# Edge loop of a graph layer on one core: a sixth row buffer, another order of filters on TensorE and softplus on ScalarE, the q0 table by a transfer

## The chip, the cores and the metric

The kernel runs on one core of a Trainium2 chip. The core has five engines that run side by side, each through its own queue of instructions in order: TensorE (PE in the rows, with PEld for its weight loads), VectorE (DVE), ScalarE (ACT), GpSimd (POOL) and SyncE (SP, which here only issues transfers). They meet at semaphores. The metric is the time of one execution on the device, in microseconds (us), as the median of several runs.

## What is computed

A graph layer and a feed-forward layer over 1250 nodes of 512 features. The change touches only the work on the 40000 edges, each with a source node, a receiver node, 32 attributes and four spherical components. The core of it:

```python
pd0 = p0[edge_dst]
ip1 = jnp.einsum('eum,eum->eu', p1[edge_dst], p1[edge_src]) / 3.0
s0 = jnp.concatenate([pd0, pd0, ip1], axis=-1)
...
w = ssp(edge_attr @ W_f1) @ W_f2 * (ssp(s0 @ W_s1) @ W_s2)
w1, w2, w3, w4 = jnp.split(w, 4, axis=-1)
x0e, x1e = split_irreps(x[edge_src])
out0 = w1 * x0e * sh0[:, None] + w4 * (jnp.einsum('eum,em->eu', x1e, sh1) / jnp.sqrt(3.0))
out1 = w2[:, :, None] * x0e[:, :, None] * sh1[:, None, :] + w3[:, :, None] * x1e * sh0[:, None, None]
out = jax.ops.segment_sum(edge_feat, edge_dst, num_segments=old_x.shape[0])
```

`ssp` is softplus less log 2. `p` and `x` are linear maps of the nodes, made once before the edge work.

## The kernel before

The program has three parts: `prepare` (node tables, and the edges sorted by receiver into ten groups of 125 nodes), `edges`, and `ffn`. `edges` handles 166 steps of 256 edges, written out one after another. All names below are those of one step s; the suffix t is one of its two halves of 128 edges, which lie on the 128 partitions.

Each engine has a `body` that is repeated per step, and it works on several steps at once, shifted against each other: while VectorE ends step i, TensorE is at the hidden layer of step i + 3, and rows are gathered for step i + 4. The path of one step through the engines is:

- SyncE loads the record of 256 edges, `rec` (L549). GpSimd gathers the source nodes' rows from memory into `rows`, two transfers a step (L562), into one of five buffers. `gather` waits until `u` and `term`, the last readers of the buffer on VectorE and ScalarE, are done, and it stands on GpSimd behind `vectors` (L571), the two products v3.
- ScalarE makes one-hots of the receivers, `oh` (L762, L766); TensorE transposes them and the attributes into `ps_tr` (L795, L797); ScalarE copies these to `ohT` and `recT` (L751, L752) and copies the piece `q0s` of the group's table `tab` in fast memory (L753), whose group number it loads into a register first.
- TensorE's `receivers` multiplies `ohT` with the table (L807); VectorE multiplies by the gathered rows, `prod` (L604), and adds halves, `pair` (L652). TensorE's `inner` transposes and sums these into `ps_hi` (L816, L817); ScalarE copies them to `ipT` (L744); TensorE's `hidden` takes `recT`, `q0s` and `ipT` (L827, L830, L832).
- ScalarE computes softplus in three dependent operations, Abs, Exp, Ln, on `soft` (L709, L712, L714). VectorE completes it to `ssp` (L626), ScalarE rounds it to `zc` (L720), VectorE makes `z` (L619, `split`, the first instruction of VectorE's body). `z` has one buffer: `split` waits until the filters of the step before have read it.
- TensorE's `filters` makes `ps_f` and `ps_s` of each half (L842, L845). ScalarE copies `ps_f` to `fs` (L727, L729), and VectorE's `weights` multiplies them to `w` (L597). `ps_f` has one buffer.
- ScalarE makes six `term` pieces per step of the rows (L737). VectorE adds them (`dot1` L633, `dot2` L638), makes `u`, `w4` and the features `feat` (L646 to L672). TensorE's `sums` adds the features by one-hot (L854), first half at the end of its body and second half at the beginning of the next. VectorE's `total` adds this to `acc` (L613).

The order of each engine's work is the order of the calls in its `body`. Nothing else sets it.

Of the kernel before, what the change touches and what calls it, by code (L numbers as in the profile page):

```python
# [17 lines left out]
F32 = mybir.dt.float32  # L18
# [428 lines left out]
def edges(nc, keep, scratch):  # L447
# [3 lines left out]
    U, R = 5, 10  # L451
    BODY = 10
    FIRST, LAST = -8, STEPS
    HEAD = 5
    BODIES = (STEPS - 10 - HEAD) // BODY
    UNROLLED = True
    with ExitStack() as ctx:
# [11 lines left out]
        rows = [sb(f"rows{k}", [128, 2, ROW]) for k in range(U)]  # L469
# [28 lines left out]
        rec_landed = [sem(f"rec_landed{k}") for k in range(R)]  # L498
        rows_landed = [sem(f"rows_landed{k}") for k in range(U)]
        names = ("rows_set off_ready oh_ready tr_done recT_ready ohT_ready q0_ready a_ready prod_ready pair_ready ip_ps "  # L500
# [5 lines left out]
        def at(r, i):  # L506
            return i if r is None else r * BODY + i

        def exists(r, i):
            return r is not None or 0 <= i < STEPS  # L510

        def slot5(i):
            return i % U

        def slot2(i):
            return i % 2

        def slot10(i):
            return i % R

        def round5(r, i):
            return i // U if r is None else r * (BODY // U) + i // U

        def round10(r, i):
            return i // R if r is None else r + i // R

        def iterations(eng, body):
            if UNROLLED:
                for i in range(FIRST, LAST + 1):
                    body(None, i)  # L530
                return
            for i in range(FIRST, HEAD):
                body(None, i)
            with eng.Fori(0, BODIES) as r:
                for i in range(HEAD, HEAD + BODY):
                    body(r, i)
            for i in range(HEAD + BODIES * BODY, LAST + 1):
                body(None, i)

        def group_of(eng, r, i):  # L540
            return eng.value_load(keep["step_group"][0:1, bass.ds(at(r, i), 1)], min_val=0, max_val=G - 1)

        @block.sync
        def _(sp):
            def body(r, i):
                if exists(r, i + 8):
                    s = at(r, i + 8)
                    wait(sp, S["out1_done"], 2 * (s - R + 1))
                    sp.dma_start(rec[slot10(i + 8)][:, :, :],  # L549
                                 scratch["sorted"][bass.ds(s * STEP, STEP), :].rearrange("(t p) r -> p t r", p=128)  # L550
                                 ).then_inc(rec_landed[slot10(i + 8)], 16)
            iterations(sp, body)

        @block.gpsimd
        def _(pool):
            def gather(r, i):
                k = slot5(i)
                pool.wait_ge(rec_landed[slot10(i)], 16 * (round10(r, i) + 1))
                wait(pool, S["u_ready"], at(r, i) - U + 1)
                wait(pool, S["term_ready"], 6 * (at(r, i) - U + 1))  # L560
                for t in range(2):
                    pool.indirect_dma_start(  # L562
                        out=rows[k][:, t, :], out_offset=None, in_=scratch["rows"],
                        in_offset=bass.IndirectOffsetOnAxis(ap=rec[slot10(i)][:, t, B_ID:B_ID + 1].bitcast(I32), axis=0)
                    ).then_inc(rows_landed[k], 16)

            def vectors(r, i, t):
                s, k = at(r, i), slot5(i)
# [12 lines left out]
            iterations(pool, body)  # L581

        @block.vector
        def _(dve):
# [5 lines left out]
            def weights(r, i):  # L590
                s = at(r, i)
# [7 lines left out]
            def products(r, i):  # L599
                s, k = at(r, i), slot5(i)  # L600
                dve.wait_ge(rows_landed[k], 32 * (round5(r, i) + 1))
# [5 lines left out]
            def total(r, i):  # L607
                s = at(r, i)
                g = group_of(dve, r, i)
# [5 lines left out]
            def split(r, i):  # L615
                s = at(r, i)
# [5 lines left out]
            def softplus(r, i):  # L622
                s = at(r, i)
# [5 lines left out]
            def dot1(r, i):  # L629
                s = at(r, i)  # L630
                term_k = term[slot2(i)]
# [3 lines left out]
            def dot2(r, i):  # L635
                s = at(r, i)
                dve.wait_ge(S["dot1_ready"], s + 1)
                dve.tensor_tensor(dot[:, 1, :, :], dot[:, 0, :, :], term[slot2(i)][:, 2, :, :], ALU.add  # L638
                                  ).then_inc(S["dot2_ready"], 1)

            def scalars(r, i):
                s, k = at(r, i), slot5(i)
# [5 lines left out]
            def halves(r, i):  # L648
                s = at(r, i)
# [5 lines left out]
            def fourth(r, i):  # L655
                s = at(r, i)
# [3 lines left out]
            def feat0(r, i):  # L660
                s = at(r, i)
# [3 lines left out]
            def outputs(r, i, t):  # L665
                s, c = at(r, i), slot10(i)
# [9 lines left out]
            def body(r, i):  # L676
                if exists(r, i + 1):
                    split(r, i + 1)
                if exists(r, i):
                    weights(r, i)  # L680
                if exists(r, i + 3):
                    products(r, i + 3)
                if exists(r, i - 1):
                    total(r, i - 1)
                if exists(r, i + 2):
                    softplus(r, i + 2)
                if exists(r, i):
                    dot1(r, i)
                if exists(r, i + 3):
                    halves(r, i + 3)  # L690
                if exists(r, i):
                    dot2(r, i)
                    scalars(r, i)
                    fourth(r, i)
                    outputs(r, i, 0)
                    feat0(r, i)
                    outputs(r, i, 1)
            iterations(dve, body)

        @block.scalar  # L700
        def _(act):
# [3 lines left out]
            def softplus(r, i):  # L705
                s = at(r, i)
# [9 lines left out]
            def rounded(r, i):  # L716
                s = at(r, i)
# [4 lines left out]
            def filters(r, i, t):  # L722
                s, c = at(r, i), slot10(i)
# [7 lines left out]
            def terms(r, i):  # L731
                s, k, c = at(r, i), slot5(i), slot10(i)
                act.wait_ge(rows_landed[k], 32 * (round5(r, i) + 1))
                wait(act, S["dot2_ready"], s - 1)
                for t in range(2):
                    for m in range(3):
                        act.activation(term[slot2(i)][:, m, t, :], rows[k][:, t, (4 + m) * MUL:(5 + m) * MUL], ACT.Copy,  # L737
                                       scale=rec[c][:, t, SH + 1 + m:SH + 2 + m]).then_inc(S["term_ready"], 1)

            def inner(r, i):  # L740
                s = at(r, i)
# [4 lines left out]
            def transposed(r, i):  # L746
                s, k = at(r, i), slot5(i)
                g = group_of(act, r, i)
# [8 lines left out]
            def onehots(r, i):  # L757
                s, c = at(r, i), slot10(i)
                act.wait_ge(rec_landed[c], 16 * (round10(r, i) + 1))
# [8 lines left out]
            def body(r, i):  # L768
# [4 lines left out]
                if exists(r, i + 2):  # L773
# [9 lines left out]
                if exists(r, i + 3):  # L783
# [711 lines left out]
```

## Time and profile before

| | us |
|---|---|
| median of 3 runs | 2645.0 (2644.27 to 2646.21) |
| the profiled execution | 2646.54 |
| its span in the trace | 2644.7 |
| edge loop, first to last start of L619 | 570.9 to 1834.2 |

| engine | busy in the span | share |
|---|---|---|
| TensorE | 1962.7 | 74% |
| VectorE | 1752.1 | 66% |
| ScalarE | 1605.4 | 61% |
| GpSimd | 1142.2 | 43% |

The profile is of one execution. Busy time counts work of an engine, not its waits or register instructions. The edge loop takes nearly half of the span; before it the tables are made and the edges sorted, after it runs the feed-forward layer, where TensorE is the busy one. In 700 to 1600 us the loop is in its steady state and TensorE's granted clock is 1.00 of full. A row of the timeline gives the start in us, the duration in us, the engine, the line and the operation with what it writes and reads; "x3" merges three of a kind in a row, and the bracket tells how long the engine was idle before it and what it then waited for. Ends of matmuls are modelled.

### The profile page before, as it was taken

Reading aid. Unit: us, or ns where it says so; the run is one execution under the profiler, and the core shown is the slowest. Engines: PE = TensorE matmul, PEld = TensorE weight load, DVE = VectorE, ACT = ScalarE, POOL = GpSimd, SP = SyncE. Lnnn points to the kernel's source line nnn. Section 1 sums busy time; section 2 is a strip of 40 time slices with the busy share of each in tenths; the row PEclk is TensorE's granted clock in tenths of the full one; section 3 lists DMA queues with packets and bytes.
Section 4 is the critical chain, followed back from the end, with each engine's and each line's share of the span. In section 5 each row is a group of like instructions: output and inputs, shape, how many; then the busy total and the mean of one; then the engine's idle time right before and its main releaser. Section 6 shows DMA issues by size and latency. Waiting matters only on the chain. (4 is left out here: it accounts for less than half of the span.)

```text
span 2644.7 us, 39784 instructions
## 1 busy us (share of the span) xinstructions
PE 1962.7 (74%) x10602; PEld 1409.5 (53%) x10602; DVE 1752.1 (66%) x3966; ACT 1605.4 (61%) x4263; POOL 1142.2 (43%) x1049
## 2 busy tenths in 40 slices
PE   0076000059999999999999999998819999999992
PEld 0055000035555555555555555554718999999992
DVE  4322000039999999999999999998426666666663
ACT  0044000059999989999999999996105555555551
POOL 3577777745555555555555555553030000000003
PEclk9966555569999999999999999998559999999996
DMA  5233111134344444434434444342337666656644
GB/s 199 81 57 57 32 28 25 28 94 126 123 131 122 127 124 125 131 121 128 130 118 132 122 126 131 123 126 70 138 109 254 211 211 202 202 200 211 210 156 125
DMA packets 141304, 341.35 MB, mean 129 GB/s; under 512 B 76195, under 2 KB 82727, under 8 KB 140375
## 3 DMA queue, kind: packets, MB, share of 16 engines
q0 software_dynamic: 45760, 169.07, 21.8%
q1 hardware_dynamic: 86747, 155.84, 18.2%
q10 hardware_dynamic: 8630, 14.55, 1.7%
q8 instruction: 64, 1.05, 0.2%
q14 instruction: 103, 0.84, 0.1%
HBM read 290.23 MB, written 42.53 MB: 126 GB/s over the span
## 5 line engine op out<-in xcount | busy, mean ns | idle before, releaser
L571 POOL TENSOR_TENSOR v<-rows,w 128x384 f32<-128x384 f32 x332 | 327.0, 1006 | 515.0 <-DVE w L597 515.0
L230 POOL DMA_INDIRECT sorted_recs<-stage,stage_pos x320 | 386.8, 1209 | 152.9 <-issue 128.3
L1398 PE MATMUL ps_h<-xT,w 128*128 128x256 f32 x3264 | 413.6, 283 | 5.4 <-DVE w L1337 5.4
L1398 PEld LDWEIGHTS ps_h<-xT,w 128*128 128x128 f32 x3264 | 407.9, 191 | 16.6 <-issue 5.3
L562 POOL DMA_INDIRECT rows<-node_rows,rec x332 | 371.8, 1120 | 84.9 <-issue 57.8
L854 PE MATMUL ps_sum<-feat,oh 128*125 128x512 f32 x664 | 317.3, 601 | 6.0 <-DVE feat L663 6.0
L737 ACT ACTIVATE term<-rows,rec 128x128 f32<-128x128 f32 x996 | 307.2, 390 | 0.0
L1261 POOL DMA_INDIRECT acc<-y_slots,slot x20 | 25.0, 1251 | 638.4 <-ACTq L1179 632.7
L795 PE MATMUL ps_tr<-ident,oh 128*125 128x128 f32 x332 | 81.2, 327 | 295.4 <-ACT oh L766 294.3
L672 DVE SCALAR_TENSOR_TENSOR feat<-u,rec,v 128x128 f32<-128x128 f32 x996 | 287.7, 341 | 0.0
L842 PE MATMUL ps_f<-w,z 64*128 64x512 f32 x664 | 242.5, 444 | 3.1 <-issue 2.8
L845 PE MATMUL ps_s<-w,z 64*128 64x512 f32 x664 | 244.2, 447 | 0.0
L795 PEld LDWEIGHTS ps_tr<-ident,oh 128*125 128x125 f32 x332 | 49.6, 188 | 356.4 <-issue 356.2
L1302 ACT ACTIVATE gate<-ps_h,raw 128x256 f32<-128x256 f32 x136 | 64.4, 474 | 250.6 <-PE ps_h L1398 250.6
L1415 PE MATMUL ps_y<-w,act_a 128*128 128x512 f32 x816 | 214.4, 398 | 0.0
L597 DVE TENSOR_TENSOR w<-ps_s,fs 128x512 f32<-128x512 f32 x332 | 212.0, 678 | 0.0
L604 DVE TENSOR_TENSOR prod<-ps_a,rows 128x768 f32<-128x768 f32 x166 | 158.2, 953 | 68.8 <-DMA rows<-node_rows,rec 55.2
L587 DVE MEMSET is_lo<- 32x1 f32 x4 | 0.2, 59 | 288.5 <-PEq L58 288.3
L842 PEld LDWEIGHTS ps_f<-w,z 64*128 64x128 f32 x664 | 98.2, 185 | 171.3 <-issue 171.3
L727 ACT ACTIVATE fs<-ps_f,rec 128x256 f32<-128x256 f32 x332 | 157.2, 474 | 43.5 <-PE ps_f L842 22.1
L827 PE MATMUL ps_hi<-recT,wf 32*128 32x256 f32 x332 | 111.0, 414 | 93.8 <-ACT ipT L744 93.8
L854 PEld LDWEIGHTS ps_sum<-feat,oh 128*125 128x125 f32 x664 | 125.1, 189 | 100.1 <-issue 89.1
(223 smaller groups left out, 4396.1 us busy)
## 6 DMA issues: line engine op xcount, KB each, us to landing
raw<-in_wc SPq DMA_DIRECT2D x136, 769.0 KB, 4.4
x_slots<-zero_slots SPq DMA_DIRECT2D x17, 512.0 KB, 6.1
xs_tile<-x_slots SPq DMA_DIRECT2D x17, 512.0 KB
y_slots<-y ACTq DMA_DIRECT2D x17, 512.0 KB, 3.4
sorted_recs<-zero_fill SPq DMA_DIRECT2D x4, 1577.0 KB, 16.4
rec<-sorted_recs SPq DMA_DIRECT2D x166, 38.0 KB, 2.3
stage<-rec_all SPq DMA_DIRECT2D x40, 148.4 KB
rows<-node_rows,rec POOLq DMA_INDIRECT x332, 4.6
```

Source lines behind the costliest of these rows:

```text
L230: pool.indirect_dma_start(out=scratch["sorted"], out_offset=bass.IndirectOffsetOnAxis(ap=stage_pos[i][:, c:c + 1], axis=0), in_=stage[i][: ...
L562: pool.indirect_dma_start(out=rows[k][:, t, :], out_offset=None, in_=scratch["rows"], in_offset=bass.IndirectOffsetOnAxis(ap=rec[slot10(i) ...
L571: pool.tensor_tensor(v3[:, t, :, :], rows[k][:, t, 4 * MUL:ROW].rearrange("p (m u) -> p m u", m=3), w[:, t, MUL:2 * MUL].unsqueeze(1).to_b ...
L597: dve.tensor_tensor(w[:, t, :], ps_s[:, t, :], fs[:, t, :], ALU.mult).then_inc(S["w_ready"], 1)
L604: dve.tensor_tensor(prod[:, :, :], ps_a[:, :, 0:3 * MUL], rows[k][:, :, 0:3 * MUL], ALU.mult).then_inc(S["prod_ready"], 1)
L672: ins = dve.scalar_tensor_tensor(feat[:, t, (1 + m) * MUL:(2 + m) * MUL], u[:, t, 1, :], rec[c][:, t, SH + 1 + m:SH + 2 + m], v3[:, t, m, ...
L737: act.activation(term[slot2(i)][:, m, t, :], rows[k][:, t, (4 + m) * MUL:(5 + m) * MUL], ACT.Copy, scale=rec[c][:, t, SH + 1 + m:SH + 2 + ...
L842: f = pe.matmul(ps_f[:, :], z[0:64, t, :], keep["w2"][0:64, h, :], start=(h == 0), stop=(h == 1))
L845: ins = pe.matmul(ps_s[:, t, :], z[64:128, t, :], keep["w2"][64:128, h, :], start=(h == 0), stop=(h == 1))
L854: pe.matmul(ps_sum[:, :], oh[c][:, t, :], feat[:, t, :], start=(t == 0), stop=(t == 1)).then_inc(S["tile_summed"], 1)
L1398: ins = pe.matmul(ps_h[f % 4][:, h, :], w1[f % 4][:, i, at:at + 128], xT[k][:, x, c, :], start=(c == 0 and i == x), stop=(c == 3 and i == LO))
L1415: ins = pe.matmul(ps_y[j][:, :], act_a[f % 4][:, i, j * 128:(j + 1) * 128], w2[f][:, v, :], start=False, stop=(f == FC - 1 and i == LO))
```

## The change

Four things, all in `edges`. The helper functions that turned a loop number into a step number go; the steps are written out as before, so this alone emits the same.

1. `rows` has six buffers (V = 6). GpSimd gathers for step s + 5, not s + 4, at the same place.
2. On TensorE `inner` of step s + 3 stands ahead of the second `filters` of step s + 1, and `hidden` behind it.
3. On ScalarE `inner` stands ahead of the second `filters` too; `terms` is cut into its two halves, and the softplus chain of step s + 3 stands between them, no longer at the end behind the one-hots.
4. The copy of `q0s` leaves ScalarE. SyncE loads the group number and issues a transfer from `tab` to `q0s`, with semaphores `q0_landed`. The records' semaphores fall from ten to five, with a wait of SyncE for the landing five steps back.

```diff
-    U, R = 5, 10
...
+    U, V, R = 5, 6, 10
...
-        rows = [sb(f"rows{k}", [128, 2, ROW]) for k in range(U)]
+        rows = [sb(f"rows{k}", [128, 2, ROW]) for k in range(V)]
...
-        rec_landed = [sem(f"rec_landed{k}") for k in range(R)]
...
+        rec_landed = [sem(f"rec_landed{k}") for k in range(U)]
+        rows_landed = [sem(f"rows_landed{k}") for k in range(V)]
+        q0_landed = [sem(f"q0_landed{k}") for k in range(U)]
...
+            def records(s):
+                wait(sp, S["out1_done"], 2 * (s - R + 1))
+                wait(sp, rec_landed[s % U], 16 * (s // U))
+                sp.dma_start(rec[s % R][:, :, :],
+                             scratch["sorted"][s * STEP:(s + 1) * STEP, :].rearrange("(t p) r -> p t r", p=128)
+                             ).then_inc(rec_landed[s % U], 16)
+
+            def tables(s):
+                k = s % U
+                g = group_of(sp, s)
+                wait(sp, S["hid_done"], s - U + 1)
+                sp.dma_start(q0s[k][:, :, :].unsqueeze(1).bitcast(F32),
+                             keep["tab"][:, bass.ds(g, 1), :, 3 * MUL:4 * MUL].bitcast(F32)).then_inc(q0_landed[k], 16)
+
+            def body(s):
+                if exists(s + 8):
+                    records(s + 8)
+                if exists(s + 5):
+                    tables(s + 5)
+            iterations(body)
...
-            def gather(r, i):
-                k = slot5(i)
-                pool.wait_ge(rec_landed[slot10(i)], 16 * (round10(r, i) + 1))
-                wait(pool, S["u_ready"], at(r, i) - U + 1)
...
+            def gather(s):
+                k = s % V
+                pool.wait_ge(rec_landed[s % U], 16 * (s // U + 1))
+                wait(pool, S["u_ready"], s - V + 1)
+                wait(pool, S["term_ready"], 6 * (s - V + 1))
...
-            def body(r, i):
-                if exists(r, i):
-                    vectors(r, i, 0)
-                    vectors(r, i, 1)
-                if exists(r, i + 4):
-                    gather(r, i + 4)
-            iterations(pool, body)
+            def body(s):
+                if exists(s):
+                    vectors(s, 0)
+                    vectors(s, 1)
+                if exists(s + 5):
+                    gather(s + 5)
+            iterations(body)
...
-                for t in range(2):
-                    for m in range(3):
...
+                for m in range(3):
+                    act.activation(term[s % 2][:, m, t, :], rows[k][:, t, (4 + m) * MUL:(5 + m) * MUL], ACT.Copy,
+                                   scale=rec[c][:, t, SH + 1 + m:SH + 2 + m]).then_inc(S["term_ready"], 1)
...
-                act.activation(q0s[k][:, :, :].unsqueeze(1),
-                               keep["tab"][:, bass.ds(g, 1), :, 3 * MUL:4 * MUL].bitcast(F32), ACT.Copy
-                               ).then_inc(S["q0_ready"], 1)
-
...
-            def body(r, i):
-                if exists(r, i + 1):
-                    filters(r, i + 1, 0)
-                if exists(r, i + 5):
-                    transposed(r, i + 5)
-                if exists(r, i + 2):
-                    rounded(r, i + 2)
-                if exists(r, i + 1):
-                    filters(r, i + 1, 1)
-                if exists(r, i + 3):
-                    inner(r, i + 3)
-                if exists(r, i + 1):
-                    terms(r, i + 1)
-                if exists(r, i + 6):
-                    onehots(r, i + 6)
-                if exists(r, i + 3):
-                    softplus(r, i + 3)
-            iterations(act, body)
+            def body(s):
+                if exists(s + 1):
+                    filters(s + 1, 0)
+                if exists(s + 5):
+                    transposed(s + 5)
+                if exists(s + 2):
+                    rounded(s + 2)
+                if exists(s + 3):
+                    inner(s + 3)
+                if exists(s + 1):
+                    filters(s + 1, 1)
+                    terms(s + 1, 0)
+                if exists(s + 3):
+                    softplus(s + 3)
+                if exists(s + 1):
+                    terms(s + 1, 1)
+                if exists(s + 6):
+                    onehots(s + 6)
+            iterations(body)
...
-                pe.wait_ge(S["q0_ready"], s + 1)
+                pe.wait_ge(q0_landed[k], 16 * (s // U + 1))
...
-            def body(r, i):
-                if exists(r, i - 1):
-                    sums(r, i - 1, 1)
-                if exists(r, i + 1):
-                    filters(r, i + 1, 0)
-                if exists(r, i + 5):
-                    transposes(r, i + 5)
-                if exists(r, i + 4):
-                    receivers(r, i + 4)
-                if exists(r, i + 1):
-                    filters(r, i + 1, 1)
-                if exists(r, i + 3):
-                    inner(r, i + 3)
-                    hidden(r, i + 3)
-                if exists(r, i):
-                    sums(r, i, 0)
-            iterations(pe, body)
+            def body(s):
+                if exists(s - 1):
+                    sums(s - 1, 1)
+                if exists(s + 1):
+                    filters(s + 1, 0)
+                if exists(s + 5):
+                    transposes(s + 5)
+                if exists(s + 4):
+                    receivers(s + 4)
+                if exists(s + 3):
+                    inner(s + 3)
+                if exists(s + 1):
+                    filters(s + 1, 1)
+                if exists(s + 3):
+                    hidden(s + 3)
+                if exists(s):
+                    sums(s, 0)
+            iterations(body)
```

TensorE, in the middle of the loop, from the matmul that ends `hidden` of one step to the end of `hidden` of the next. `ps_sum` is `sums`, `ps_f` and `ps_s` are `filters`, `ps_a` is `receivers`, `ps_hi` from `pair` and `prod` is `inner`. Before:

```order
L807 MATMUL ps_a<-tab,ohT 128x384
...
L807 MATMUL ps_a<-tab,ohT 128x384 x3
L842 MATMUL ps_f<-w,z 128x512 [waits w_ready,fs_ready,z_ready]
L845 MATMUL ps_s<-w,z 128x512
...
L816 MATMUL ps_hi<-ident,pair 128x128 [waits ssp_ready,pair_ready]
...
L817 MATMUL ps_hi<-ident,prod 128x128
L827 MATMUL ps_hi<-recT,wf 128x256 [waits ip_ready,q0_ready,recT_ready]
...
L832 MATMUL ps_hi<-ipT,ws1c 128x256
```

With the change, the same stretch:

```order
L772 MATMUL ps_a<-tab,ohT 128x384
...
L772 MATMUL ps_a<-tab,ohT 128x384 x3
L780 MATMUL ps_hi<-ident,pair 128x128 [waits ssp_ready,pair_ready]
L781 MATMUL ps_hi<-ident,prod 128x128
...
L805 MATMUL ps_f<-w,z 128x512 [waits w_ready,fs_ready,z_ready]
...
L808 MATMUL ps_s<-w,z 128x512
L791 MATMUL ps_hi<-recT,wf 128x256 [waits ip_ready,q0_landed0,recT_ready]
...
L796 MATMUL ps_hi<-ipT,ws1c 128x256
```

The second pair of filters has moved from ahead of `inner` to between `inner` and `hidden`, and `hidden` now waits for `q0_landed`.

ScalarE, one body, from the copies of the second filters on. Before:

```order
L753 ACTIVATE q0s<-tab 125x256
L720 ACTIVATE zc<-ssp,sign 128x256 [waits z_ready,ssp_ready]
L727 ACTIVATE fs<-ps_f,rec 128x256 [waits f_ps,w_ready]
...
L744 ACTIVATE ipT<-ps_hi 128x256 [waits hid_done,ip_ps]
L737 ACTIVATE term<-rows,rec 128x128 [waits dot2_ready,rows_landed0]
L737 ACTIVATE term<-rows,rec 128x128 x5
L762 ACTIVATE off<-iota,rec 128x125 [waits oh_ready,rec_landed0]
...
L766 ACTIVATE oh<-off 128x250 [waits tile_summed,off_ready]
L709 ACTIVATE soft<-ps_hi 128x256 [waits ssp_ready,hid_done]
L712 ACTIVATE soft<-soft 128x256 [waits abs_ready]
```

With the change:

```order
L690 ACTIVATE zc<-ssp,sign 128x256 [waits z_ready,ssp_ready]
L712 ACTIVATE ipT<-ps_hi 128x256 [waits hid_done,ip_ps]
L697 ACTIVATE fs<-ps_f,rec 128x256 [waits f_ps,w_ready]
...
L706 ACTIVATE term<-rows,rec 128x128 [waits dot2_ready,rows_landed2]
L706 ACTIVATE term<-rows,rec 128x128 x2
L680 ACTIVATE soft<-ps_hi 128x256 [waits ssp_ready,hid_done]
L683 ACTIVATE soft<-soft 128x256 [waits abs_ready]
L685 ACTIVATE soft<-soft,half 128x256 [waits exp_ready]
L706 ACTIVATE term<-rows,rec 128x128 [waits dot2_ready,rows_landed2]
L706 ACTIVATE term<-rows,rec 128x128 x2
L726 ACTIVATE off<-iota,rec 128x125 [waits oh_ready,rec_landed2]
```

The copy to `q0s` is gone; `ipT` stands ahead of the second `fs`; the three operations on `soft`, with their wait for `hid_done`, stand between three and three of `term`, and the one-hots come last.

## Rows read from the trace of the kernel before

**Rows 1.** Source view of line 619: durations in ns, first and last start in us.

```profile
L619 DVE SCALAR_TENSOR_TENSOR z<-ssp,is_lo,zc x166: 467/475/486, 570.9 to 1834.2; 128x256 fp32r<-128x256 f32 x166
```

**Rows 2.** Windows view: PE, PEld, DVE, ACT, POOL busy us (instructions), PEclk, DMA, GB/s.

```profile
700.00:1600.00 900.00, 829.95 (x3984) 492.59 (x3985) 855.96 (x2111) 827.85 (x2462) 496.04 (x469) 1.00 0.41 126
```

**Rows 3.** Waits view, 700 to 1600 us: waiting engine and line, releaser: us, times, longest.

```profile
PE ps_hi L827 <- ACT ipT L744: 66.1, 117, 0.6
DVE prod L604 <- DMA rows<-node_rows,rec: 42.9, 62, 1.4
...
ACT ipT L744 <- PE ps_hi L817: 32.9, 112, 0.4
```

**Rows 4.** Timeline, VectorE, one step without a late gather, one with.

```profile
1000.80 0.48 DVE L619 SCALAR_TENSOR_TENSOR z<-ssp,is_lo,zc 128x256 fp32r<-128x256 f32 x1
...
1003.26 0.68 DVE L613 TENSOR_TENSOR acc<-ps_sum,acc 125x512 f32 x1
...
1004.19 0.42 DVE L633 TENSOR_TENSOR dot<-term 128x256 f32<-128x256 f32 x1
...
1004.52 0.42 DVE L652 TENSOR_TENSOR pair<-prod 128x256 f32<-128x256 f32 x1
...
1008.04 0.48 DVE L619 SCALAR_TENSOR_TENSOR z<-ssp,is_lo,zc 128x256 fp32r<-128x256 f32 x1
...
1010.14 0.96 DVE L604 TENSOR_TENSOR prod<-ps_a,rows 128x768 f32<-128x768 f32 x1 [0.42 <-DMA rows<-node_rows,rec]
```

**Rows 5.** Timeline, TensorE, from one hidden to the next.

```profile
1007.21 0.67 PE L827 MATMUL ps_hi<-recT,wf 32*128 32x256 f32 x2 [0.56 <-ACT ipT L744]
...
1008.58 1.88 PE L854 MATMUL ps_sum<-feat,oh 128*125 128x512 f32 x4
...
1012.39 0.49 PE L842 MATMUL ps_f<-w,z 64*128 64x512 f32 x1
...
1013.06 0.49 PE L816 MATMUL ps_hi<-ident,pair 128*128 128x128 f32 x2
...
1013.83 0.39 PE L817 MATMUL ps_hi<-ident,prod 128*128 128x128 f32 x2
...
1014.78 0.67 PE L827 MATMUL ps_hi<-recT,wf 32*128 32x256 f32 x2 [0.56 <-ACT ipT L744]
...
1015.72 0.60 PE L832 MATMUL ps_hi<-ipT,ws1c 128*128 128x256 f32 x2
```

**Rows 6.** Timeline, ScalarE, one body from Abs to the next one-hots.

```profile
1009.74 0.37 ACT L709 ACTIVATE soft<-ps_hi 128x256 f32<-128x256 f32 x1
...
1010.59 0.51 ACT L714 ACTIVATE soft<-soft,half 128x256 f32<-128x256 f32 x1
...
1011.22 0.47 ACT L727 ACTIVATE fs<-ps_f,rec 128x256 f32<-128x256 f32 x1
...
1012.42 0.40 ACT L753 ACTIVATE q0s<-tab 125x256 fp32r x1
...
1012.72 0.49 ACT L720 ACTIVATE zc<-ssp,sign 128x256 fp32r<-128x256 f32 x1
...
1014.25 0.38 ACT L744 ACTIVATE ipT<-ps_hi 128x256 f32<-128x256 f32 x1 [0.30 <-PE ps_hi L817]
1014.53 1.85 ACT L737 ACTIVATE term<-rows,rec 128x128 f32<-128x128 f32 x6
...
1016.28 0.68 ACT L762 ACTIVATE off<-iota,rec 128x125 f32<-128x125 f32 x2
```

**Rows 7.** Transfer queues (packets, MB, share of 16 engines) and issues, 700 to 1600 us.

```profile
q0 software_dynamic: 18774, 107.66, 37.5%
q1 hardware_dynamic: 31843, 4.56, 3.3%
...
rec<-sorted_recs SPq DMA_DIRECT2D x118, 38.0 KB, 2.3
rows<-node_rows,rec POOLq DMA_INDIRECT x234, 4.5
```

More of the change, by code:

```diff
@@ L504, in edges @@
         block = ctx.enter_context(nc.Block())
[L506 to L541, printed above, removed]
+        def exists(s):
+            return 0 <= s < STEPS
@@ L543, in _, with iterations, group_of @@
+        def iterations(body):
+            for s in range(-8, STEPS + 1):
+                body(s)
+        def group_of(eng, s):
+            return eng.value_load(keep["step_group"][0:1, s:s + 1], min_val=0, max_val=G - 1)
         @block.sync
         def _(sp):
-            def body(r, i):
[L546 to L551, printed above, removed]
@@ L674, in outputs @@
                 ins.then_inc(S["out1_done"], 1)
-            def body(r, i):
-                if exists(r, i + 1):
-                    split(r, i + 1)
-                if exists(r, i):
-                    weights(r, i)
-                if exists(r, i + 3):
-                    products(r, i + 3)
-                if exists(r, i - 1):
-                    total(r, i - 1)
-                if exists(r, i + 2):
-                    softplus(r, i + 2)
-                if exists(r, i):
-                    dot1(r, i)
-                if exists(r, i + 3):
[L690 to L698, printed above, removed]
+            def body(s):
+                if exists(s + 1):
+                    split(s + 1)
+                if exists(s):
+                    weights(s)
+                if exists(s + 3):
+                    products(s + 3)
+                if exists(s - 1):
+                    total(s - 1)
+                if exists(s + 2):
+                    softplus(s + 2)
+                if exists(s):
+                    dot1(s)
+                if exists(s + 3):
+                    halves(s + 3)
+                if exists(s):
+                    dot2(s)
+                    scalars(s)
+                    fourth(s)
+                    outputs(s, 0)
+                    feat0(s)
+                    outputs(s, 1)
+            iterations(body)
         @block.scalar
@@ L703, in _, with softplus @@
             act.wait_ge(S["rows_set"], 8)
-            def softplus(r, i):
-                s = at(r, i)
+            def softplus(s):
                 act.wait_ge(S["hid_done"], s + 1)
@@ L720, in rounded, with filters @@
                 act.activation(zc[:, :], ssp[:, :], ACT.Copy, scale=sign[:, :]).then_inc(S["zc_ready"], 1)
-            def filters(r, i, t):
-                s, c = at(r, i), slot10(i)
+            def filters(s, t):
+                c = s % R
                 n = 2 * s + t
@@ L729, in filters, with terms, inner @@
                 act.activation(fs[:, t, 2 * MUL:4 * MUL], ps_f[:, 2 * MUL:4 * MUL], ACT.Copy).then_inc(S["fs_ready"], 1)
-            def terms(r, i):
-                s, k, c = at(r, i), slot5(i), slot10(i)
-                act.wait_ge(rows_landed[k], 32 * (round5(r, i) + 1))
+            def terms(s, t):
+                k, c = s % V, s % R
+                act.wait_ge(rows_landed[k], 32 * (s // V + 1))
                 wait(act, S["dot2_ready"], s - 1)
-                for t in range(2):
-                    for m in range(3):
[L737 to L741, printed above, removed]
+                for m in range(3):
+                    act.activation(term[s % 2][:, m, t, :], rows[k][:, t, (4 + m) * MUL:(5 + m) * MUL], ACT.Copy,
+                                   scale=rec[c][:, t, SH + 1 + m:SH + 2 + m]).then_inc(S["term_ready"], 1)
+            def inner(s):
                 act.wait_ge(S["ip_ps"], s + 1)
@@ L809, in receivers, with inner @@
                 ins.then_inc(S["a_ready"], 1)
-            def inner(r, i):
-                s = at(r, i)
+            def inner(s):
                 pe.wait_ge(S["pair_ready"], s + 1)
@@ L846, in filters, with sums @@
                 ins.then_inc(S["s_ps"], 1)
-            def sums(r, i, t):
-                s, c = at(r, i), slot10(i)
+            def sums(s, t):
+                c = s % R
                 if t == 0:
```

112 lines of the change are left out of this document (46 added, 66 removed).

## The prediction

> **What bounds the kernel now.** I read the busy time of a stretch first, then the waits of that stretch, then where one step of each engine begins, in the timeline. Only the edge loop matters: its first and last instruction of line 619 start at 570.9 and 1834.2 us [rows 1], so its 165 spacings take 1263.3 us, 7.656 each, and nothing outside it is edited. In the steady 900 us (117.5 steps) VectorE is busy 95%, TensorE 92%, ScalarE 92% [rows 2]. With three engines so near, shares do not name the bound; their waits do.
>
> VectorE has one wait: for a gather, 42.9 us in 62 of 117 steps, at most 1.4 [rows 3]. Without it a step takes 7.24 us (1000.80 to 1008.04 [rows 4]); this is the shortest spacing of line 619, found 51 times in the 165. TensorE has one wait: hidden (L827) waits for ipT, 0.56 in every step, 66.1 us [rows 3]. Its steps are 7.57 apart (1007.21 to 1014.78 [rows 5]), and 112 of its 165 spacings are just that: a floor of its own. The two alternate: VectorE gains 0.33 in a step without a late gather and loses it in the next. TensorE's floor alone makes 165 x 7.57 = 1249 us; late gathers add the other 14. ScalarE waits 32.9 us for inner (L817) [rows 3]; its busy 827.85 us [rows 2] make 7.05 a step.
>
> **Six row buffers.** POOL issues the gather of step s+5 where it issued s+4, behind the same two products and the same u_ready and term_ready values; use comes one step later. A row that came at most 1.4 us late [rows 3] now comes 7.24 - 1.4 = 5.8 us early. VectorE's 0.37 a step goes. Its issue cost on POOL is unchanged and POOL is half idle (496.04 of 900 [rows 2]).
>
> **inner ahead of the second filters on TensorE.** From the rows at 1007.21 to 1014.78 [rows 5]: hidden 1.37 until the sums start, sums 1.88, second filters 0.67 (1012.39 to 1013.06), inner 1.16 (1013.06 to 13.83 + 0.39), then 0.56 for the round over ScalarE (0.03 to its start, 0.53 from its start at 1014.25 [rows 6] to hidden). In the new order the 0.67 of filters lies in that 0.56, so the step is 7.57 - 0.56 = 7.01. Bounds: a whole 0.56 saved, or none where ScalarE takes up ipT late; 0.11 of cover is to spare. TensorE becomes faster than VectorE, and what is late next is VectorE's pair: it ends 4.14 after the step's start (1004.52 + 0.42 - 1000.80 [rows 4]), and inner would stand ready at about that time.
>
> Behind inner there now queue the filters; their results are wanted by VectorE's weights and by the split that overwrites z. Timetable from the split as 0: pair 4.14, inner 4.34 to 5.50, filters to 6.2, hidden to 7.7. The split of the next step at 7.24 is 1.0 behind the filters; the second weights about 2. Both are hidden.
>
> **q0 off ScalarE.** It removes 0.30 of ScalarE's time a step (from L753 to the next start, 1012.42 to 1012.72 [rows 6]) and a register load. ScalarE's work is 7.05 - 0.30 = 6.75. SyncE, which only waits for line 672, takes the load, a wait for hid_done of a step four back (long true) and a transfer of 250 pieces of 512 bytes, 128 KB. It is issued three steps, 21.7 us, ahead of hidden. No such transfer is in the trace; the nearest land in 2.3 us (records) and 4.5 (gathers) [rows 7], so 12 us would still be hidden. Engine time: the records' packets cost 0.033 x 900 x 16 / 31843 = 0.015 us each; bytes cost the gathers 0.375 x 900 x 16 / 107.66 MB = 0.050 us per KB [rows 7]. So the new transfer takes at most 250 x 0.015 + 128 x 0.050 = 10.1 engine-us, 0.63 us on each of 16. A gather can thus land some 0.6 later, of 5.8 spare. I take zero.
>
> The Trainium skill, "DMA: Bandwidth & Descriptors", section Issuing engines are not separate DMA queues, says that transfers from SyncE, ScalarE and GpSimd share the 16 engines and interleave, so the new transfer is not free for the gathers. By that rule the gathers are later as in rival 3, and by the rows the sum is unchanged.
>
> **softplus up on ScalarE.** Abs starts 0.99 after hidden ends (1008.15 + 0.60 is the pattern, seen here as 1015.72 + 0.60 = 1016.32 against 1009.74 + 7.57 = 1017.31 [rows 5, 6]), with terms and one-hots ahead of it. Now it stands between the halves of terms, and ScalarE waits there for hidden. Queued behind: three terms (VectorE's dot1), the one-hots, the next first copies, transposed, rounded and ipT. That closes a loop that did not exist: hidden 1.54, handover 0.03, softplus 1.36 (1009.74 to 1010.59 + 0.51), half the terms 0.88 (1014.53 to 1016.28, halved), one-hots 1.03 (1016.28 to 1017.31), copies and transposed 1.20 (1011.22 to 1012.42), rounded 0.49, ipT to hidden 0.53 [rows 5, 6]. Sum 7.06, under 7.24. The terms end at 7.73 + 1.36 + 0.88 = 10.0, dot1 wants them at 7.24 + 3.39 = 10.63 [rows 4].
>
> A second loop, VectorE and TensorE: acc start to pair end 1.68 (1003.26 to 1004.94 [rows 4]), inner 1.16, filters 0.67, hidden 1.37, sums 1.88 [rows 5] = 6.76, and two handovers. Each is at least the 0.03 seen towards ScalarE and at most 0.37 (1002.89, the sums' end by the pattern of 1008.58 less 7.57 plus 1.88, to acc at 1003.26). So 6.82 to 7.50; I take 0.17 each, 7.10, because 0.37 holds time in which nobody waited.
>
> **Sum.** VectorE's own 7.24 becomes the bound. 165 x (7.656 - 7.24) = 68.6 us. The loop's fill (its first spacings are not near the floor) gives back 1 to 2. The profiled run took 2646.5 with a span of 2644.7, against a median of 2645.0; so its span falls to some 2577.5, and the median to 2645.0 - 67 = 2578.
>
> **Rivals.**
> 1. A new loop takes over: the second loop at its upper end, 7.50, or the ScalarE one a little longer than worked out. For: margins of 0.14 to 0.18 in sums of nine rows. Against: each term is an upper reading. 7.33 to 7.50 gives 2591 to 2619.
> 2. TensorE keeps its 7.57: ScalarE reaches ipT late (it works through rounded ahead of it), or filters between inner and hidden cost what they hide. Then only the late gathers go: 165 x (7.656 - 7.57) = 14, 2631. Against: ScalarE's work falls to 6.75.
> 3. The transfers interleave until gathers land over 5.8 later: then the row wait comes back and the kernel stays near 2645. Against: 0.63 us of engine time a step.
> 4. Slower: ScalarE's waits add up instead of covering each other. It now waits in turn for inner (0.28 a step [rows 3]), for the filters (0.67 + 0.15 - 0.38 = 0.44) and for hidden, with a handover of 0.2 at each of the two new places: 6.75 + 0.28 + 0.44 + 0.4 = 7.87, 165 x 0.21 = 35 more, 2680. It decides from 7.66 on. Against: while it waits for the filters, TensorE is just what it follows; it would have to be 0.6 worse than the loop of 7.06.
>
> **Numbers.** VectorE's floor, 2573 to 2590: 0.68. Rival 1: 0.18. Rival 2: 0.06. Rival 3: 0.03. Rival 4: 0.05. The range takes the first two: from 2573 (68.6 and some 3 for run to run) to 2619. Under 0.2% (5.3 us) a measurement of this kernel cannot tell a change. Faster 0.93, same 0.02, slower 0.05.
>
> **What would show it.** Right: line 604's wait for the gather is gone; the spacings of the split are 7.24 nearly all; VectorE is busy about 99% of the stretch; hidden's wait for ipT is near zero and TensorE's remaining wait stands in front of inner, for pair. ScalarE's waits stand at the first filter copy of the second half and at Abs. Wrong: a VectorE wait for sums, terms, ssp or zc (rival 1), TensorE still 7.57 (2), a row wait (3), idle ScalarE of over 0.6 a step in front of Abs with VectorE waiting for dot1's terms (4). The forecast falls if VectorE's own instructions get longer when they meet TensorE and POOL in another phase.

## The result, and the profile after

The changed kernel takes 2786.94 us (median of 4, 2782.05 to 2791.87) where the kernel before takes 2644.64: a ratio of 1.0537, with an interval of 1.0518 to 1.0557. It is 142 us slower where I had forecast 67 less. The profiled run took 2782.05 with a span of 2780.3.

The source view of VectorE's split, in the changed kernel line 597 (durations in ns, first and last start in us), answers to [rows 1]:

```profile
L597 DVE SCALAR_TENSOR_TENSOR z<-ssp,is_lo,zc x166: 478/484/487, 571.1 to 1968.5; 128x256 fp32r<-128x256 f32 x166
```

The 165 spacings take 1397.4 us, 8.47 each, against 7.656. That is 134.1 of the 135.6 us between the two spans: all but 1.5 of the loss is in the edge loop. The usual spacing is 8.35 to 8.38; the first two (13.61 and 10.90) and five of about 10 us bring the mean to 8.47. The windows view for 700 to 1600 us (columns as in [rows 2]):

```profile
700.00:1600.00 900.00, 759.39 (x3629) 458.06 (x3630) 791.50 (x1924) 718.12 (x2132) 437.99 (x426) 0.99 0.43 130
```

No engine is full any more: VectorE is busy 88%, TensorE 84%, ScalarE 80%, where they were 95, 92 and 92. So the bound is not the work of one engine; the rows below show a loop through several. The waits view of 700 to 1700 us (us in total, times, longest) shows where the engines idle:

```profile
PE ps_tr L760 <- issue: 130.2, 119, 1.1
ACT ipT L712 <- PE ps_hi L781: 128.5, 118, 2.3
...
DVE acc L592 <- PE ps_sum L817: 80.2, 119, 0.7
...
DVE z L597 <- PE ps_s L808: 41.7, 118, 1.9
ACT fs L697 <- PE ps_f L805: 41.1, 118, 0.8
```

Of [rows 3], the wait of VectorE for gathers and that of hidden for ipT are gone, as forecast. But TensorE's transposes (line 760, before line 795) now wait 1.1 us in each of 119 steps, and the view gives no cause ("issue"). And the view has no line for Abs (L680): ScalarE never waits there for hidden. The timeline of TensorE shows one step, from the second filters and hidden (L791) to the next:

```profile
999.16 0.49 PE L805 MATMUL ps_f<-w,z 64*128 64x512 f32 x1
...
999.83 0.69 PE L791 MATMUL ps_hi<-recT,wf 32*128 32x256 f32 x2
...
1004.85 0.46 PE L760 MATMUL ps_tr<-ident,oh 128*125 128x128 f32 x2 [1.08 <-issue]
...
1005.72 0.97 PE L772 MATMUL ps_a<-tab,ohT 125*128 x4 [0.20 <-issue]
...
1006.53 0.38 PE L780 MATMUL ps_hi<-ident,pair 128*128 128x128 f32 x2
...
1007.52 0.49 PE L805 MATMUL ps_f<-w,z 64*128 64x512 f32 x1
...
1008.18 0.69 PE L791 MATMUL ps_hi<-recT,wf 32*128 32x256 f32 x2
```

and that of ScalarE what happens meanwhile:

```profile
999.97 0.47 ACT L697 ACTIVATE fs<-ps_f,rec 128x256 f32<-128x256 f32 x1 [0.33 <-PE ps_f L805]
...
1000.61 0.98 ACT L706 ACTIVATE term<-rows,rec 128x128 f32<-128x128 f32 x3
1001.49 0.38 ACT L680 ACTIVATE soft<-ps_hi 128x256 f32<-128x256 f32 x1
...
1002.76 0.97 ACT L706 ACTIVATE term<-rows,rec 128x128 f32<-128x128 f32 x3
...
1003.63 0.67 ACT L726 ACTIVATE off<-iota,rec 128x125 f32<-128x125 f32 x2
...
1004.34 0.41 ACT L730 ACTIVATE oh<-off 128x250 f32<-128x250 f32 x1
...
1004.66 0.46 ACT L697 ACTIVATE fs<-ps_f,rec 128x256 f32<-128x256 f32 x1
...
1007.62 0.38 ACT L712 ACTIVATE ipT<-ps_hi 128x256 f32<-128x256 f32 x1 [1.02 <-PE ps_hi L781]
```

The last one-hot (L730) ends at 1004.34 + 0.41 = 1004.75, and the transposes start at 1004.85. They take the one-hots of the step that ScalarE's body has just made. Before the change these one-hots stood ahead of softplus; now they stand behind it. So each step's transposes wait for the softplus that stands ahead of their one-hots, and everything behind the transposes on TensorE waits with them. That closes a loop, and two ways lead back from TensorE to softplus:

- Through the second filters and ScalarE's copies of them, which now stand behind ipT: filters to copy 0.81 (999.16 to 999.97), copies to terms 0.64, first half of terms to Abs 0.88, softplus 1.27, second half of terms 0.87, one-hots until the transposes 1.22, to receivers 0.87, to inner 0.81, to the second filters 0.99. The sum is 8.36, the spacing of the two rows of line 805.
- Through hidden: second filters to hidden 0.67 and hidden to Abs 1.66 (999.83 to 1001.49), 2.33 as on the first way. But here nothing was waited for: Abs starts right behind the terms in every step of the steady stretch, with no idle time, and 0.11 after hidden's (modelled) end. Where Abs does wait for hidden (the run with softplus up alone, below), it starts 0.04 after that end.

So the first way is the one that binds, and hidden is some 0.07 us from binding. No run separates the two, and the next experiment opens both.

### The profile page after: what moved, and what is told of

The parts are those of the page before. It is cut to its first block and busy times, and to the rows that moved or that the text cites. A ratio compares the mean times of both kernels' runs of the same rounds, so it can differ in the third digit from the quotient of the medians.

```text
span 2780.3 us, 40103 instructions
## 1 busy us (share of the span) xinstructions
PE 1977.9 (71%) x10602; PEld 1429.2 (51%) x10602; DVE 1769.8 (64%) x3966; ACT 1552.6 (56%) x4097; POOL 1124.1 (40%) x1049
## 5 line engine op out<-in xcount | busy, mean ns | idle before, releaser
L543 POOL DMA_INDIRECT rows<-node_rows,rec x332 | 356.7, 1074 | 84.9 <-issue 57.8
L706 ACT ACTIVATE term<-rows,rec 128x128 f32<-128x128 f32 x996 | 323.7, 392 | 0.0
L772 PE MATMUL ps_a<-tab,ohT 125*128 x664 | 166.8, 374 | 35.6 <-issue 35.1
L592 DVE TENSOR_TENSOR acc<-ps_sum,acc 125x512 f32 x166 | 114.8, 692 | 115.1 <-PE ps_sum L817 115.1
```

The costliest lines, as they stand in the source:

```text
L543: pool.indirect_dma_start(out=rows[k][:, t, :], out_offset=None, in_=scratch["rows"], in_offset=bass.IndirectOffsetOnAxis(ap=rec[s % R][:, ...
L706: act.activation(term[s % 2][:, m, t, :], rows[k][:, t, (4 + m) * MUL:(5 + m) * MUL], ACT.Copy, scale=rec[c][:, t, SH + 1 + m:SH + 2 + m]) ...
L772: ins = pe.matmul(ps_a[:, t, 0:3 * MUL].unsqueeze(1).unsqueeze(1), ohT[k][:, t, :], keep["tab"][:, bass.ds(g, 1), h:h + 1, 0:3 * MUL], sta ...
```

## The experiments

The step given with each is the distance of the first and last split, by 165.

**One-hots early.** The changed kernel with one call moved on ScalarE.

```diff
                 if exists(s + 2):
                     rounded(s + 2)
+                if exists(s + 6):
+                    onehots(s + 6)
...
                 if exists(s + 1):
                     terms(s + 1, 1)
-                if exists(s + 6):
-                    onehots(s + 6)
```

> The changed kernel with one call moved on ScalarE: the one-hots of step s+6 stand behind rounded, ahead of inner, no longer last. Theory (one-hots late): in the changed kernel one step is the loop hidden, softplus, second half of terms, one-hots, transposes, receivers, inner, second filters, hidden: 1.67 + 1.27 + 0.88 + 1.22 + 0.87 + 0.81 + 0.99 + 0.66 = 8.37 us, from its timeline. With the one-hots out of that loop it opens and VectorE's own 7.24 us is the bound: near 2577 us, TensorE's transposes wait for nothing, its wait stands ahead of inner. Rival (the transfer for q0, SyncE's register load or the records' five shared semaphores hold up TensorE's transposes, whose wait the profile gives no cause for): the records' part is untouched, so 2780 to 2790 again.

Measured: 2594.71 us, ratio 0.9814 (0.9786 to 0.9843) to the kernel before; 7.357 a step. One call moved takes 192 us off the changed kernel. It is 1.6 to 2.1% faster than the kernel before; of the other runs below, only the three at 2597 to 2599 are as fast. The windows and waits views for 700 to 1600 us:

```profile
700.00:1600.00 900.00, 860.85 (x4166) 514.84 (x4166) 900.00 (x2207) 818.03 (x2445) 637.90 (x489) 1.00 0.49 149
```

```profile
PE ps_hi L780 <- DVE pair L626: 40.4, 123, 1.3
ACT ipT L712 <- PE ps_hi L781: 14.3, 14, 1.1
```

VectorE is busy the whole 900 us, and the one wait left to TensorE's matmuls is in front of inner, for pair. Abs again waits for nothing. That is the picture that I had forecast for the changed kernel, some 17 us above its number. The rival, that the transfers or semaphores hold the transposes up, falls: they are all still there. Both ways back to softplus led over the late one-hots, so this run shows that their place is the cause, and not which way was the longer.

**Softplus up alone.** The kernel before with this one part.

```diff
                 if exists(r, i + 1):
-                    terms(r, i + 1)
-                if exists(r, i + 6):
-                    onehots(r, i + 6)
+                    terms(r, i + 1, (0,))
                 if exists(r, i + 3):
                     softplus(r, i + 3)
+                if exists(r, i + 1):
+                    terms(r, i + 1, (1,))
+                if exists(r, i + 6):
+                    onehots(r, i + 6)
```

> The kernel before with the softplus chain between the two halves of terms and the one-hots last on ScalarE, nothing else: no transfer for q0, five buffers, TensorE's order as it was. Theory (one-hots behind a softplus that waits for hidden): the loop goes over the one-hots and over ipT too: 1.60 + 1.28 + 0.88 + 1.20 + 0.87 + 0.85 + 0.67 + 1.16 + 0.56 = 9.07 us a step, 2645 + 165 x 1.41 = 2878. Rival (q0's transfer, SyncE or the semaphores are to blame): none of them is in it, so near 2645.

Measured: 2894.16 us in one run, 9.18 a step. This part alone costs more than the whole change, because without the new order on TensorE the round over ipT lies in the loop as well. Waits view, 700 to 1600 us:

```profile
DVE acc L613 <- PE ps_sum L856: 177.7, 98, 2.9
...
PE ps_tr L797 <- issue: 101.7, 99, 1.0
...
ACT soft L709 <- PE ps_hi L834: 82.9, 98, 0.9
```

The same 1.0 us in front of the transposes, and no transfer for q0 in the kernel. Here ScalarE does wait for hidden in front of Abs, 0.85 a step: without inner ahead of the filters the loop closes through ipT and hidden.

**Six buffers alone.** The kernel before with `rows` and `rows_landed` of six and `gather(r, i + 5)`.

> The kernel before with six row buffers and the gather one step earlier, nothing else. Theory: VectorE's wait for gathers vanishes, TensorE's floor of 7.57 us stays: 165 x (7.656 - 7.57) = 14 us less, 2631. Rival (gathers were the bound of VectorE and TensorE only followed them): 7.24 us a step, 2577. Rival that the deeper gather costs: over 2645.

Measured: 2631.35, ratio 0.9939 (0.9918 to 0.996). Source view of the split, and waits view:

```profile
L619 DVE SCALAR_TENSOR_TENSOR z<-ssp,is_lo,zc x166: 471/477/486, 569.3 to 1820.5; 128x256 fp32r<-128x256 f32 x166
```

```profile
PE ps_hi L827 <- ACT ipT L744: 67.2, 119, 0.6
```

1251.2 us for 165 spacings, 7.58; nearly every single one is 7.57 or 7.58. VectorE waits for no gather, and TensorE's 0.56 for ipT is untouched. The mechanism holds, and so do the 14 us within the noise: the two loops differ by 12 us, the medians by 13 to 15.

**Inner up alone.** The kernel before with `inner` ahead of the second `filters` on TensorE and on ScalarE.

```diff
+                if exists(r, i + 3):
+                    inner(r, i + 3)
                 if exists(r, i + 1):
                     filters(r, i + 1, 1)
-                if exists(r, i + 3):
-                    inner(r, i + 3)
```

> The kernel before with inner ahead of the second filters on TensorE and on ScalarE, nothing else. Theory: ScalarE's copies of the second filters now wait for TensorE, and the loop pair, inner, filters, copies, terms, one-hots, softplus, ssp, pair is 0.11 + 1.0 + 0.83 + 0.65 + 1.75 + 1.03 + 1.36 + 1.00 = 7.73 us: VectorE waits for softplus, 2645 + 12 = 2657. Rival (TensorE's 0.56 is gained, as I predicted): late gathers remain the bound, about 7.6, 2625 to 2640.

Measured: 2686.86, ratio 1.0132 (1.0112 to 1.0152), 7.90 a step. Slower, and by more than the expected 12 us. Waits view:

```profile
PE ps_hi L816 <- DVE pair L652: 52.8, 114, 0.5
DVE ssp L626 <- ACT soft L714: 50.1, 107, 0.8
```

VectorE waits for softplus, 50.1 us in 107 steps, and TensorE for pair, which stands behind ssp. These are waits of the expected loop; its size was 0.14 short of the usual spacing of 7.87. The gathers are late in 17 steps only, 5.6 us in all.

**Group load early.** The changed kernel with TensorE's register load ahead of the transposes.

```diff
+                if exists(s + 4):
+                    g = group_of(pe, s + 4)
                 if exists(s + 5):
                     transposes(s + 5)
                 if exists(s + 4):
-                    receivers(s + 4)
+                    receivers(s + 4, g)
```

> The changed kernel with TensorE's load of the group number moved from behind the transposes to ahead of them. In the changed kernel transposes to receivers takes 0.87 us where it took 0.46 before the change. Theory: the register load stands in TensorE's queue behind transposes that wait, and is paid in full there; ahead of them it runs while they wait, 0.4 us of the 8.37 goes: 165 x 0.4 = 66, some 2720. Rival (the 0.87 is the round over ScalarE's copy, or TensorE's own time): 2787 again.

Measured: 2690.49, ratio 1.0171 (1.0143 to 1.02), 7.92 a step: 96 us less than the changed kernel. Its timeline, where 0.87 stood between transposes and receivers:

```profile
1006.82 0.45 PE L760 MATMUL ps_tr<-ident,oh 128*125 128x128 f32 x2 [1.09 <-issue]
...
1007.25 0.96 PE L771 MATMUL ps_a<-tab,ohT 125*128 x4
```

It is 0.43 now, so 0.44 a step, 73 us, is the register load. The five spacings of about 10 us in the changed kernel are gone too (behind the first two, the longest here is 7.93), another 8, and the first two are 5.6 shorter together. That makes 87 of the 91 us between the two loops. So the late one-hots cost twice: the transposes wait, and the load behind them can no longer run ahead.

**q0 back on ScalarE, in the changed kernel.** The transfer, its semaphores and SyncE's load undone, the copy behind `recT` again.

> The changed kernel with one of its four parts undone: the copy to q0s back on ScalarE, no transfer. Theory: the copy is not in the loop over the one-hots; ScalarE waits 1.0 us a step for inner behind it, which takes the 0.3 in: 2787 again. Rival (the transfer, or SyncE's waits, hold TensorE's transposes up): near 2645 or below. A rival on the other side (the copy is in the loop): 0.3 x 165 = 50 more, 2837.

Measured: 2785.14, ratio 1.0503 (1.0476 to 1.053). No difference from the changed kernel can be told. The transfer neither helps nor harms there.

**q0 back on ScalarE, with one-hots early.**

> The run with early one-hots, and the copy to q0s back on ScalarE behind recT, no transfer for it. Theory (q0 on ScalarE lengthens a loop over both engines): hidden and sums 3.18, first filters to their copy 0.83, copies 0.65, transposed 0.55, q0 0.30, rounded 0.49, one-hots 1.03, ipT to hidden 0.53 = 7.56 us a step, 2645 - 165 x 0.10 = 2629. Rival (the transfers for q0 are what makes gather issues take 4 to 5 us now and then, which stretches VectorE's dot1; without them the step is 7.24 flat): 2577.

Measured: 2612.46, ratio 0.9858 (0.984 to 0.9875), 7.46 a step, between the two theories. Waits view:

```profile
PE ps_hi L785 <- ACT ipT L702: 59.5, 121, 0.8
...
ACT soft L670 <- PE ps_hi L790: 25.0, 119, 0.2
```

Hidden waits for ipT again, 59.5 us in 121 steps. Once the loop over the one-hots is open, the transfer is worth 12 us by the two ratios and 18 by the medians. The usual step is 7.45 where it was 7.24 with the transfer, which is more, but the run with the transfer has the stretched dot1 described below. My loop of 7.56 was 0.1 too long.

**Softplus last, with one-hots early.** The call of `softplus` behind `terms(s + 1, 1)`.

> The run with early one-hots, and softplus again the last of ScalarE's body, behind both halves of terms. Theory: with the one-hots out of the way ssp has room either way, VectorE's 7.24 us stays the bound and the cut through terms is worth nothing: 2595 as with early one-hots. Rival (the early softplus is needed for VectorE's ssp): VectorE waits for it, each 0.1 us is 16, 2610 to 2650.

Measured: 2597.3, ratio 0.9796 (0.9778 to 0.9814), 7.365 a step. The cut through terms and the early softplus are worth nothing that can be told: 2597.3 against 2594.71.

**Five buffers, with one-hots early.**

```diff
-    U, V, R = 5, 6, 10
+    U, V, R = 5, 5, 10
...
-                if exists(s + 5):
-                    gather(s + 5)
+                if exists(s + 4):
+                    gather(s + 4)
```

> The run with early one-hots, with five row buffers and gathers for step s+4 as before the change. Theory: a gather loop over two steps binds: second weights to prod of the next step 8.1 us (0.1, products 1.97, 0.15, 1.3, landing 4.6), prod to the second weights of the step after 7.33, 15.4 in two steps, 7.7 a step as in the kernel before: 2640 to 2655, with VectorE waiting for gathers in half the steps. Rival (gathers were late only because TensorE held things up): 7.24 to 7.35, 2577 to 2600.

Measured: 2656.59 (2646.81 to 2663.95, 10 runs), ratio 1.003 (1.0011 to 1.0049), 7.70 a step. Waits view:

```profile
DVE prod L584 <- DMA rows<-node_rows,rec: 39.0, 69, 2.6
```

VectorE waits for gathers again in 69 steps, and the step is as long as in the kernel before, as the theory had it. The sixth buffer is worth 14 us alone and some 57 to 62 (by ratio, by median) when TensorE no longer holds the pace: the parts do not add.

**Why early one-hots stay above 7.24.** There 142 of the 165 spacings are 7.24, but 19 of VectorE's dot1 (L609) are stretched, 18 of them to about 1.47:

```profile
L609 DVE TENSOR_TENSOR dot<-term x166: 401/408/1482, 581.0 to 1794.1; 128x256 f32<-128x256 f32 x166
```

One of them, VectorE and then GpSimd in the timeline:

```profile
1000.09 1.47 DVE L609 TENSOR_TENSOR dot<-term 128x256 f32<-128x256 f32 x1
```

```profile
986.78 3.98 POOL L543 DMA_INDIRECT rows<-node_rows,rec  x1 [0.30 <-issue]
...
992.91 5.12 POOL L543 DMA_INDIRECT rows<-node_rows,rec  x1 [0.16 <-issue]
...
999.30 1.97 POOL L552 TENSOR_TENSOR v<-rows,w 128x384 f32<-128x384 f32 x2
```

Two gather issues took 3.98 and 5.12 us where the usual is 0.98, so the products v began at 999.30 and ended at 1001.27, beside dot1, which ran until 1001.56. In normal steps they are over before dot1 starts. It is so in all 19: GpSimd's product runs beside dot1, and dot1 ends 0.28 to 0.29 after it; where they do not meet, dot1 takes 0.40 to 0.43. The stretch, 19 x 1.06 = 20 us, is what parts the loop's 7.357 a step from 7.24 (19 us in 165 steps). Two runs ask where this comes from.

```diff
-                if exists(s + 5):
+                if 0 <= s + 5 < U:
                     tables(s + 5)
...
-                pe.wait_ge(q0_landed[k], 16 * (s // U + 1))
+                pe.wait_ge(q0_landed[k], 16)
```

> The run with early one-hots, where only the first five transfers to q0s are issued; the later steps use what lies in the five buffers, so the copy of the group's table and SyncE's load of its number are left out of 161 steps. It separates the transfers from the pace. Theory (the transfers for q0 crowd the gathers out of the queue, so that now and then two gather issues on GpSimd take 4 and 5 us, its products come late, and VectorE's dot1 takes 1.47 instead of 0.41 us beside them): without them all steps are 7.24, 165 x 0.12 = 19 us less than with early one-hots, 2576. Rival (GpSimd's long gather issues come from the pace of 7.24 us itself): 2595 again, with some 40 long issues.

Measured: 2598.62, ratio 0.9806 (0.9783 to 0.9828). Dot1 there:

```profile
L609 DVE TENSOR_TENSOR dot<-term x166: 407/426/1522, 582.6 to 1798.0; 128x256 f32<-128x256 f32 x166
```

Still up to 1.52, in 20 steps, and 42 of the 332 gather issues take over 2.5 us where 40 did with the transfers: the transfers for q0 are not the cause. Then pair and dot1 exchanged on VectorE:

> The run with early one-hots, with VectorE's pair and dot1 exchanged. There, in every eighth step or so, GpSimd's products come late behind two long gather issues and dot1, which reads two tiles of fast memory, takes 1.47 instead of 0.41 us. Theory (what stands in that place and has two inputs in fast memory is held until GpSimd's product is done): now pair, which is such an instruction too, takes about 1.5 us in those steps, dot1 never; the time stays within 5 us of 2595. Rival (something of dot1 itself, as its terms from ScalarE): dot1 stays the one that is stretched, pair keeps 0.42.

Measured: 2597.08 in one run. Neither theory was tested, since the long issues did not come at all. Source view of the gathers:

```profile
L543 POOL DMA_INDIRECT rows<-node_rows,rec x332: 947/981/1473, 551.4 to 1759.4; - x166
```

None takes over 1.47 us, no pair and only one dot1 (1.21, near the end) is stretched. Each step is 7.36 instead: dot2, which needs the result of dot1, now follows right behind it and starts 0.45 after it, where pair and dot2 started 0.33 and 0.34 after the instruction ahead of them. So the long issues came in the three runs whose usual step is 7.24 with six row buffers, and in no other. In the kernel before and in the run with five buffers, some 50 single steps are 7.24 and no issue is long. That the pace makes them is a guess that fits; what in the gather queue does is open.

## Why the prediction was wrong

- **Six row buffers**: right. VectorE's wait for gathers went in the changed kernel, and alone the part gives the 14 us.
- **inner ahead of the second filters**: the 0.56 did go. "What is late next is VectorE's pair" is right with early one-hots (0.33 a step), but alone the part makes pair itself late, as it stands behind ssp and so behind softplus. I followed what stands behind inner on TensorE and not what stands behind it on ScalarE, whose filter copies now wait for TensorE (0.35 a step in the changed kernel) and push terms, one-hots and softplus back. Alone the part costs some 35 us by ratio and 42 by median.
- **q0 off ScalarE**: zero delay for the gathers was right, and worth nothing in the changed kernel; 12 to 18 us once the loop is open. With the transfers the gathers land in 4.8 us at the median and without them in 4.7, and the time is the same, 2594.71 and 2598.62. The share of the queue that carries SyncE's transfers is 3.4% without and 9.8% with them, which makes 7.6 engine-us a transfer where I allowed 10.1 (estimate: 0.064 x 900 x 16 / 122). The Trainium skill, "DMA: Bandwidth & Descriptors", section Issuing engines are not separate DMA queues, says that all transfers share the engines and interleave; the trace does not contradict it, and the loss is too small to measure here.
- **softplus up on ScalarE: the step that failed.** I listed "the one-hots" among what is queued behind softplus, and closed the loop only on ScalarE: 7.06. I did not ask who waits for the one-hots. It is TensorE's transposes in the very next body, and behind them in order stand receivers, inner, filters and hidden. In place of 7.06 the loop is 8.36, 1.1 over VectorE's floor: 134 us more than before, where I had 69 less. "ScalarE waits there for hidden" was wrong too: it idles in front of ipT (1.09 a step) and of the second filter copies (0.35), never in front of Abs.
- **The register load** on TensorE is a term that I did not price: 0.44 a step that was hidden behind matmuls and is paid when the instruction ahead of it waits.
- **Rival 1** had the kind, a new loop that takes over, but at most 7.50 and never slower than before.
- **Rival 4** had the sign, with a chance of 0.05, and a price of 2680. ScalarE's waits do add up to the longer step, but the terms are others: for inner 1.09 in place of 0.28, for the filters 0.35 in place of 0.44 and a handover of 0.2, for hidden none. It took the wait for inner over from the kernel before, and just that wait grows by the loop. Its sign, idle time of over 0.6 in front of Abs, did not come.
- **VectorE's floor of 7.24**: right as a floor. With the one-hots ahead of inner the kernel runs at 7.24 in nearly nine steps of ten. With that one call in another place the change comes near the forecast of 2578: 2594.71, of which 20 us are the stretched dot1.

## What to carry to other kernels

When a step is moved behind a wait, follow each result made behind it to its reader, then everything queued in order behind that reader, until the path comes back to the wait; a loop that is summed on one engine alone is only a lower bound. Where two ways lead back, look at which wait the rows show; a dependency that could bind need not. A reader that takes the result in the very next body of the pipeline has no slack of a step, whatever the shift in its name suggests. Test each part of a bundled change alone: here the gains of the parts (14 alone, some 60 in company) depend on which loop binds.

## What the runs showed of the hardware

- A register load from fast memory that stood in TensorE's queue behind waiting matmuls put the next matmuls 0.44 us later (transposes to receivers 0.87 us, and 0.43 with the load ahead of the transposes).
- VectorE's dot1, an addition of two tiles of fast memory, took 1.47 instead of 0.41 us when GpSimd's products ran beside it (ended 1001.27, dot1 1001.56), in 18 steps of that run. VectorE's prod and w, one of whose two inputs is a result of TensorE (ps_a, ps_s), took the same time beside GpSimd's products as without them (0.94 and 0.67 us). This agrees with the Trainium skill, "SBUF — State Buffer", section Who interferes with whom: a VectorE instruction with two inputs in that memory contends with a GpSimd instruction that reads it. The order of the kernel keeps them apart in normal steps.
- Gather issues on GpSimd took about 4 and 5 us in pairs, 40 to 42 of 332 over 2.5 us, in the three runs whose usual step was 7.24 us, and never over 1.7 in the kernel before; the cause is not shown.
